# Casts of weight pieces and tokens moved from ScalarE and VectorE to transfers, in a two-layer Mamba and attention kernel

### What is the reference?

```
xn = _layernorm(x)                                   # x: 2 x 1024 x 256, f32
x  = x + attn0(xn) + ffn0(xn)
xn = _layernorm(x)
x  = x + attn1(xn) + ffn1(xn)

# attn0, the end of it (norm_w and W_out are the first output weights)
y = yf * rrms * norm_w
return y @ W_out

# ffn0: the weights pass through a ternary quantiser with a straight-through term, in bf16
w = w_fp32.astype(bfloat16)
w_g = w.reshape(-1, 64)
scale = clip(mean(abs(w_g)), 1e-08)
q = clip(round(w_g / scale), -1, 1)
w_hat = (q * scale).reshape(w.shape)
return w + stop_gradient(w_hat - w)
...
h = silu(gate) * up;  hn = rms_norm(h);  out = hn @ wq_p
```

### What does the change do?

The bf16 copies of pieces 1 and 2 are made by transfers that GpSimd issues, in place of a VectorE cast (piece 1) and a ScalarE cast (piece 2). The tokens' high halves of both spans are cast by a GpSimd transfer from `xnT`; GpSimd issues the first one once the third piece has been loaded, ahead of the two weight casts. The first span's low halves go from GpSimd to VectorE, behind its first pair of convolutions. The four products of the first output weights with `norm_w` go from GpSimd to ScalarE, one in each of the feed-forward's steps 3 to 6.

```diff
-    def to_bf16(act, p):
-        act.wait_ge(ld_gu[p], 16)
-        nc.scalar.copy(wb[p], stage[p]).then_inc(wb_ready[p], 1)
+    def to_bf16_sent(pool, p):
+        pool.wait_ge(ld_gu[p], 16)
+        nc.gpsimd.dma_start(wb[p], stage[p]).then_inc(wb_ready[p], 16)
...
     def small_products(pool):
-        for i in range(NZ):
-            nc.gpsimd.tensor_tensor(g.wo0[:, i, :], g.wo0[:, i, :], g.nw[:, i:i + 1].broadcast_to([P, D]),
-                                    ALU.mult).then_inc(wo0_scaled, 1)
...
+    def scale_out_weights(act, i):
+        nc.scalar.activation(g.wo0[:, i, :], g.wo0[:, i, :], ACT.Copy, scale=g.nw[:, i:i + 1]).then_inc(wo0_scaled, 1)
...
-            def low_turned(s):
-                for k in range(KD):
-                    evacuated(pool, ("turn", s, k))
-                    nc.gpsimd.tensor_tensor(g.xlo[:, k, :], g.xnT[:, k, :], g.xhi[:, k, :], ALU.subtract).then_inc(xlo_ready, 1)
+            def high_turned(s):
+                evacuated(pool, ("turn", s, KD - 1))
+                nc.gpsimd.dma_start(g.xhi[:, :, :], g.xnT[:, :, :]).then_inc(xhi_cast, 16)
...
-            pool.wait_ge(setup.quantised[0], 1)
-            low_turned(0)
+            pool.wait_ge(setup.ld_gu[2], 16)
+            high_turned(0)
+            for p in range(1, 3):
+                setup.to_bf16_sent(pool, p)
             setup.value_bias(pool)
             setup.small_products(pool)
...
+                if s == 0:
+                    high_turned(1)
...
-                nc.scalar.copy(g.xnT[:, k, :], bank_of(tile)).then_inc(xnT_ready, 1)
-                if k == KD - 1:
-                    for kk in range(KD):
-                        nc.scalar.copy(g.xhi[:, kk, :], bank_of(("turn", s, kk))).then_inc(act_read, 1)
+                nc.scalar.copy(g.xnT[:, k, :], bank_of(tile)).then_inc(act_read, 1)
...
             take_conv(0, 5)
-            setup.to_bf16(act, 2)
             setup.small_loaded(act)
...
+                    if 3 <= j < 3 + NZ:
+                        setup.scale_out_weights(act, j - 3)
...
             def low_turned(s):
+                dve.wait_ge(xhi_cast, 16 * (s + 1))
                 for k in range(KD):
-                    evacuated(dve, ("turn", s, k))
...
             setup.straight_through(dve, nc.vector, 0)
-            setup.to_bf16_early(dve, 1)
             setup.keep(dve, 1)
...
             convolve_pair(0)
+            low_turned(0)
             setup.straight_through(dve, nc.vector, 1)
```

More of the change, by code:

```diff
@@ L527, in banks_read @@
         pe.wait_ge(bo_ready, 1)
-        pe.wait_ge(wo0_scaled, NZ)
     def keep(dve, p):
@@ L542, in straight_through @@
         engine.wait_ge(joined, p + 1)
-        engine.wait_ge(wb_ready[p], 1)
+        engine.wait_ge(wb_ready[p], 16 if p else 1)
         ops.tensor_tensor(signed[p], signed[p], wb[p], ALU.subtract).then_inc(diff_ready, 1)
@@ L625, in one_sequence @@
     act_read, dve_read = sem("act_read"), sem("dve_read")
-    xnT_ready, xlo_ready = sem("xnT_ready"), sem("xlo_ready")
+    xhi_cast, xlo_ready = sem("xhi_cast"), sem("xlo_ready")
     dt_act, dt_ready, acum_ready, acum_stored = sem("dt_act"), sem("dt_ready"), sem("acum_ready"), sem("acum_stored")
@@ L1778, in project @@
                 ring_free(pe, tile)
-                pe.wait_ge(xnT_ready, KD * (tile[1] + 1))
+                evacuated(pe, ("turn", tile[1], KD - 1))
                 for k in range(KD):
@@ L1788, in project_steps @@
                 ring_free(pe, tile)
-                pe.wait_ge(xnT_ready, KD * (s + 1))
+                evacuated(pe, ("turn", s, KD - 1))
                 for k in range(KD):
@@ L1867, in mix @@
                 pe.wait_ge(yf_ready, TT * s + i + 1)
+                if s == 0 and i == 0:
+                    pe.wait_ge(setup.wo0_scaled, NZ)
                 for i2 in range(NZ):
```

### What did one profiled run look like?

The page is one execution under the profiler, slowest core; times in us unless marked ns, Lnnn a source line. Parts: engine busy times, 40 slices in busy tenths (PEclk is TensorE's granted clock), DMA queues, the critical chain, the costliest instruction groups (busy, mean ns, idle before and its releaser), DMA issues. The chain is left out here.

```text
span 240.8 us, 4890 instructions; the slowest of 8 cores (238.8 to 240.8 us)
## 1 busy us (share of the span) xinstructions
PE 206.4 (86%) x1702; PEld 127.0 (53%) x1702; DVE 203.6 (85%) x433; ACT 170.3 (71%) x333; POOL 52.8 (22%) x69
## 2 busy tenths in 40 slices
PE   0056978979999997788999989999989889989893
PEld 0032434434464657576444677688855556555552
DVE  0589999997969999999989999999878968989712
ACT  2299999998689997079788799962156465545561
POOL 3220519103200044042202300535413200000000
PEclk9997999999999999999999999999999999999999
DMA  5899745024422021102000002129902992000000
GB/s 145 267 306 284 252 74 176 12 78 65 65 46 87 3 90 37 56 0 87 0 3 0 3 12 80 33 70 124 109 7 74 124 115 25 3 24 5 1 5 22
DMA packets 13973, 17.85 MB, mean 74 GB/s; under 512 B 2870, under 2 KB 11894, under 8 KB 13686
## 3 DMA queue, kind: packets, MB, share of 16 engines
q1 hardware_dynamic: 12796, 16.48, 30.1%
q0 software_dynamic: 1152, 1.05, 2.8%
HBM read 12.25 MB, written 0.29 MB: 52 GB/s over the span
## 5 line engine op out<-in xcount | busy, mean ns | idle before, releaser
L1781 PE MATMUL mm<-xnT,win 128*128 128x512 f32 x80 | 36.5, 599 | 0.9 <-DVE x L1314 0.9
L1803 PE MATMUL mm<-xparts,wguT 128*128 128x512 f16 x128 | 28.8, 379 | 1.5 <-DVE h L1614 1.2
L1781 PEld LDWEIGHTS mm<-xnT,win 128*128 128x128 f32 x80 | 14.6, 190 | 17.2 <-issue 14.9
L1803 PEld LDWEIGHTS mm<-xparts,wguT 128*128 128x128 bf16 x128 | 12.1, 98 | 17.0 <-DVE h L1614 1.9
L910 ACT ACTIVATE arena_b<-arena_b,dtok 128x128 f32<-128x128 f32 x64 | 20.2, 394 | 0.0
L1389 DVE CUSTOM_DVE_ANT_0 hacc<-mm,mask 128x512 bf16<-128x512 f32 x25 | 16.7, 681 | 2.5 <-PE mm L1883 2.5
L820 POOL TENSOR_TENSOR arena_d<-arena_d 128x256 f32<-128x256 f32 x7 | 7.4, 1060 | 50.3 <-ACT arena_d L1191 50.3
L2128 PE MATMUL bank_s<-xs_mem,arena_c 128*32 128x128 f32 (+3 forms) x384 | 15.8, 255 | 1.7 <-DVE zs_mem L1708 0.7
L1271 DVE SCALAR_TENSOR_TENSOR arena_a<-arena_a,cw 128x512 f32<-128x512 f32 x21 | 16.1, 769 | 0.5
L507 PE MATMUL bank_t<-xs_mem,pairs 128*128 128x512 bf16 x3 | 1.6, 528 | 17.2 <-ACT xs_mem L481 17.2
L1869 PE MATMUL mm<-wo,arena_b 128*128 128x256 f32 x64 | 15.1, 385 | 0.0
(11 more groups left out here) (269 smaller groups left out, 546.7 us busy)
## 6 DMA issues: line engine op xcount, KB each, us to landing
arena_b<-acum_d SPq DMA_DIRECT2D x8, 512.0 KB, 3.8
arena_c<-in_w_gate_up SPq DMA_DIRECT2D x2, 1024.0 KB, 11.9
arena_a<-arena_a SPq DMA_DIRECT2D x12, 128.0 KB, 6.2
arena_b<-arena_a SPq DMA_DIRECT2D x12, 128.0 KB, 6.9
win<-in_W_in SPq DMA_DIRECT2D x1, 1312.0 KB, 17.2
x<-in_u SPq DMA_DIRECT2D x2, 512.0 KB, 9.3
arena_a<-in_w_proj SPq DMA_DIRECT2D x1, 1024.0 KB, 19.6
arena_c<-h POOLq DMA_DIRECT2D x8, 128.0 KB, 2.4
```

Of the source, the lines that this page charges most:

```text
L1781: last = nc.tensor.matmul(bank_of(tile)[0:cols, :], g.win[:, k, c0:c0 + cols], g.xnT[:, k, :], start=(k == 0), stop=(k == KD - 1))
L1803: last = nc.tensor.matmul(bank_of(tile), g.wguT[:, k, col:col + P], part[:, k, :], start=(k == 0 and part is g.xhi), stop=(k == KD - 1 and ...
```

### How long did it take before?

| what | value |
|---|---|
| time before, median of 2 runs | 250.78 us (242.1 and 259.46) |
| the profiled execution: its time, and the span of its slowest core | 242.54 us, 240.8 us |
| busy over the span: TensorE, VectorE, ScalarE, GpSimd | 206.4, 203.6, 170.3, 52.8 us |
| 23 to 31 us: TensorE, VectorE, ScalarE, GpSimd busy; DMA share | 7.45, 7.83, 7.91, 3.63 of 8.00; 0.79 |
| 31 to 39 us, the same | 6.32, 7.90, 8.00, 3.82 of 8.00; 0.54 |
| 39 to 47 us, the same | 8.00, 7.93, 7.95, 4.06 of 8.00; 0.16 |
| 47 to 54 us, the same | 5.96, 6.79, 6.99, 0.00 of 7.00; 0.26 |
| 54 to 66 us, the same | 11.59, 9.93, 8.81, 3.78 of 12.00; 0.42 |
| 72 to 84 us, the same | 12.00, 11.43, 11.88, 0.00 of 12.00; 0.11 |
| six convolution steps on VectorE (L1285), from 30.69 us | 4.04 us |
| casts of the tokens' high halves on ScalarE (L947), two per span | 1.12 us (from 17.25), 1.08 us (from 69.23) |
| low halves of the second span on VectorE (L1246), two | 1.29 us (from 75.22) |
| cast by a transfer of h, 128 x 512 (L848) | 2.4 us from issue to landing |

### Faster or slower?

Run time went up by 3.2%.

The change makes the kernel slower: the ratio of its undisturbed executions to those of before is 1.032 (95% interval 1.027 to 1.037). They took 248.96 to 251.84 us, against 242.1 to 242.7 us. (The median over all its executions, 262.8 us, holds many in which the cores of a die run at a lower clock, as half of those of before do; they are left out of every comparison here.) The profiled execution took 249.67 us.

What follows compares the result with a forecast made beforehand. VectorE's list was taken as the bound until 54 us, TensorE after it. A gain of 3 us, minus 1 for waits, minus 1 for DMA, plus 0.5: about 1.5 us off 242.3, so 240.8 us, range 237.5 to 244.5.

Steps and rivals of the forecast that it cites:

- VectorE's list is the bound until 54 us: Before the first feed-forward: VectorE, busy 7.8 to 7.9 of every 8 us from 23 us, sets the pace.
- Less contention with GpSimd is worth about 3 us: VectorE's early products and convolution steps: faster without GpSimd beside them, about 3 us, of which one goes to waits.
- ScalarE loses a cast of 2.02 us ahead of its decays: ScalarE's early list: sheds 1.12 us of high halves and the 2.02 us cast ahead of the decays.
- DMA takes 1 us off: Queue ahead of the decay rows: three casts, 2.5 MB of source, delay rows, decays and first gate; 1 us off the gain.
- The casts hold the rows back by 4 to 5 us, about 244 us: Strongest opposing case: small loads and decay rows late, first gate after 48.77 us, about 244 us; no separate chance given.
- The second span's high halves cost nothing: Second span: high halves land some 3 us after the turn, VectorE wants them about 6 us after; nothing lost.
- The four scalings on ScalarE: Scalings of the output weights, moved to ScalarE: an estimated 1.6 us, in a stretch where it has room.
- the 0.5 us that a lighter ScalarE in the second span was to give: Second span: ScalarE has less to do there, counted as a gain of 0.5 us.

### Why was the prediction wrong?

The forecast was 240.8 us, a little faster; the kernel takes about 250, 3.2% more than before. The main cause is DMA traffic: the casting transfers of the two weight pieces run on the DMA engines beside and ahead of SyncE's small loads, the store of the decay sums to DRAM and the load of them back as decay rows (loads that copy the sums to all partitions). ScalarE needs these rows for its decays, its z tiles follow the decays, and the first gate product follows the z tiles. The load of the rows came 5.5 us later in the mean of the eight cores, and the first gate 4.6 us. With the two weight casts put back on VectorE and ScalarE alone, the ratio to before is 1.001; with the same three transfers added to the kernel before, with no engine's work taken away, it is 1.027.

Point by point:

- **VectorE's list is the bound until 54 us.** This step failed. VectorE was busy 7.9 of every 8 us, but the first gate was released by ScalarE's z tiles: by ScalarE's own list before, and by the decay rows with the change. VectorE had to be done only by the first gate-times-up product. With the weight casts put back, that product came 1.2 us earlier than before and the kernel was no faster, as the first gate stayed at 48.1 us in the mean. A full engine is not by itself the one that sets the next stage's start.
- **Less contention with GpSimd is worth about 3 us.** The mechanism is right: without GpSimd beside it a 128x2048 product took 1.23 instead of 2.06 us, and six convolution steps 4.67 instead of 5.29. The Trainium skill's page "SBUF — State Buffer", section "Who interferes with whom", says that a VectorE instruction with two SBUF inputs contends with a GpSimd instruction that reads SBUF; by that rule, the trace agrees (2.06 against 1.23 us). Its worth on the path was nothing. VectorE's scan, which makes the sums for the decay rows, did end 2.8 us earlier in the mean (27.1 against 29.9 us), but the stores of these sums stand behind small loads in SyncE's list, whose issues lasted until 31.5 us. On the slowest core VectorE then even waits 2.08 us for the same decay row.
- **ScalarE loses a cast of 2.02 us ahead of its decays.** It does, and then waits 7.15 us at the same place (6.9 us in the mean). With both weight casts put back ScalarE still waited 0.55 to 1.93 us for the row, behind its cast, on four of the eight cores. So little was to be won there. An estimate: before, the row's load was issued at 34.1 us in the mean, and on those four cores it took about 4.0 us from this issue to the decays; that gives 38.1 us, 1.3 us ahead of the decays of before (39.4), where the cast took 2.02.
- **DMA takes 1 us off.** This is the term that was mis-sized: it took 4.6 us at the first gate. The three casts were weighed by a queue 0.54 to 0.79 busy, which sounds like room. Yet they fill the engines, as the trace before could have told: its eight casts of h, with 2 MB of source, took 2.8% of 240.8 us of all sixteen engines, 6.7 us, so 2.5 MB are some 8.4 us by this rate (an estimate), and shares of 0.79 and 0.54 over 23 to 31 and 31 to 39 us leave 5.4 us free. With the change, between 20 and 40 us the queue of GpSimd's transfers took 33% of sixteen engines' time, 6.6 us of all of them, in 432 packets. From 28 to 36 us the share was 0.95 to 1.18, where it had been 0.16 to 0.66. Piece 1 took 8.9 us from issue to landing and piece 2 11.1 us. What stands behind them is no bulk load but a chain of short ones: the last small load's issue at 30.57, four stores whose issues took 4.92 instead of 1.69 us, their landing, and only then the row's load, 4.35 us later on the slowest core than on the slowest core before. The Trainium skill's page "DMA: Bandwidth & Descriptors", section "Issuing engines are not separate DMA queues", says that transfers of ScalarE, SyncE and GpSimd interleave on the same sixteen engines; by that rule, the trace agrees, for beside GpSimd's casts the issues of SyncE's four stores took 4.92 us instead of 1.69.
- **The casts hold the rows back by 4 to 5 us, about 244 us.** That was the other side as the prediction named it, and its mechanism is the one that happened. Its time was too low because the delay was netted against VectorE's savings, which were not on that path, and because a second loss follows.
- **Not foreseen: TensorE's clock.** After an idle stretch of 5.68 us the granted clock was 0.50 (1.2 GHz), and the first 32 gate and up products took 9.60 us; with unused products in the gap it was 1.00 (2.4 GHz) and they took 7.07 us. From first gate to turned tokens that is 21.2 against 19.0 us in the mean, 2.2 us less with them, a little more than the 1.9 us by which this stretch had grown over before (19.3 us).
- **The second span's high halves cost nothing.** That held: the transfer, issued at 76.39 us, landed 3.8 us later, and VectorE's low halves of the second span (82.05 us) have no wait in the trace. The four scalings on ScalarE, 0.50 us each, 2.0 in all where 1.6 was estimated, cost nothing either: with only the two weight casts put back, the kernel keeps both and has a ratio of 1.001. The same ratio shows nothing of the 0.5 us that a lighter ScalarE in the second span was to give.

Delay of the first gate, 4.6 us, and slower first gates, 1.9 us, make 6.6 us by the unrounded means, against 6.7 us that the mean span of the cores grew.

What stays open: why exactly the four stores' issues grow, from 1.69 to 4.92 us on the slowest cores and from 1.52 to 4.06 us in the mean (from 1.8 to 6.6 us among the eight cores of the changed kernel). The full DMA engines beside it are shown, and that the growth goes with the transfers; where in the path the issues are held was not separated. Whether the order of SyncE's loads alone would mend it, with the decay stores ahead of the last small loads, was not tried.

### What carries over to other kernels?

A cast moved to a transfer is not free: it is paid in DMA time. Price it by what it takes of all DMA engines (here 6.6 us for 2.5 MB of source), at the rate of a like transfer in the trace, against the time that the engines have free there, and look for short latency chains, a store that is loaded back, that start within that time. Before counting an engine's savings, find which wait releases the first instruction of the next stage: here a full VectorE was not it, and taking work off ScalarE ahead of a wait only made the wait longer. Follow the store and the load through the list of the engine that issues them, too: here the sums were ready 2.8 us earlier, and the small loads ahead of their stores held them. Send a transfer whose result is wanted late behind the transfers that are wanted soon; one piece moved so took the ratio from 1.032 to 1.018.

### What did the runs show of the hardware that was not expected?

- A casting transfer inside SBUF is no cheaper for the DMA engines than a load of as many bytes, and its price goes with the bytes rather than with the packets. The three casts moved 1.31 MB in 33% of sixteen engines over 20 us, 5.0 us for each MB; before, the eight casts of h moved 1.05 MB in 2.8% of 240.8 us, 6.4 us for each MB, and SyncE's queue 16.48 MB in 30.1%, 4.4 us for each MB. By packets the same casts come to 0.24 us (432 packets) and 0.09 us (1152 packets).
- With the DMA engines full, SyncE's issues themselves took longer: 1.26 to 1.83 us for each of the last three small loads, where before they took 0.43 to 0.49 us.
- Unused work can win time back: 4.45 us of products in a gap kept the clock at 1.00 and made the stretch behind it 2.2 us shorter, with a ratio for the kernel of 1.024 against 1.032, a gain near the noise. 8.85 us of them lost more than that (1.048).
